# Decay attention in steps of four heads by one chunk, with a table of stage times

**Profile.** The page is one execution under the profiler, slowest core; times in us unless marked ns, Lnnn a source line. Parts: engine busy times, 40 slices in busy tenths (PEclk is TensorE's granted clock), DMA queues, the critical chain, the costliest instruction groups (busy, mean ns, idle before and its releaser), DMA issues.

```text
span 4126.4 us, 81753 instructions
## 1 busy us (share of the span) xinstructions
PE 3803.8 (92%) x25100; PEld 1995.3 (48%) x25100; DVE 3042.8 (74%) x6175; ACT 2708.6 (66%) x4866; POOL 1424.3 (35%) x1236
## 2 busy tenths in 40 slices
PE   5998898898894899999999999989999998999997
PEld 4777777777773333333333333333333333333333
DVE  4655645645653588888878888978888887888885
ACT  2444444444441388887668888767888875888885
POOL 3222222222221433334433333443333444333332
PEclk8999999999996599999889999989999998999998
DMA  1000000000002344444334444433444443444441
GB/s 27 8 15 9 8 16 9 8 16 9 8 11 48 55 64 64 64 63 68 63 60 64 63 61 64 69 63 63 64 64 62 65 69 57 63 61 61 61 63 32
DMA packets 159273, 191.89 MB, mean 47 GB/s; under 512 B 28384, under 2 KB 83296, under 8 KB 158832
## 3 DMA queue, kind: packets, MB, share of 16 engines
q1 hardware_dynamic: 150784, 184.52, 27.8%
q10 hardware_dynamic: 8048, 1.81, 0.2%
HBM read 23.66 MB, written 8.44 MB: 8 GB/s over the span
## 4 chain that ended last, share of the span: by engine, by line
PE 55%; issue 5%; DVE 4%; POOL 2%; ACT 1%; DMA 0%; SPq 0%; DVEq 0%; POOLq 0%; ACTq 0%
PE b_ps L1343 21%; PE b_ps L1372 17%; PE b_ps L1325 4%; PE b_ps L1416 3%; PE b_ps L1410 2%; PE b_ps L1396 2%; PE b_ps L1424 2%; DVE b_mx L1157 2%; PE b_ps L1403 2%; PE b_ps L1380 1%; ACT b_nrows L1268 1%; DVE b_hx L1140 1%; DVE b_stats L1127 0%; PE b_ps L1357 0%; DVE b_xi L1140 0%
## 5 line engine op out<-in xcount | busy, mean ns | idle before, releaser
L1157 DVE TENSOR_REDUCE b_mx<-b_ps 128x1 f32<-128x512 f32 x3072 | 1955.6, 684 | 366.1 <-PE b_ps L1343 344.9
L1236 ACT ACTIVATE b_prob<-b_ps 128x512 f32<-128x512 f32 x3072 | 1665.8, 595 | 400.7 <-PE b_ps L1357 390.9
L1343 PE MATMUL b_ps<-b_kst,b_qst 48*128 48x512 f32 x3072 | 1175.2, 462 | 75.0 <-DVE b_mx L1157 58.5
L1357 PE MATMUL b_ps<-b_qst,b_kst 50*128 50x512 f32 x3072 | 1167.1, 457 | 2.0 <-ACT b_prob L1236 2.0
L1343 PEld LDWEIGHTS b_ps<-b_kst,b_qst 48*128 48x128 f32 x3072 | 482.6, 191 | 967.8 <-DVE b_mx L1157 786.7
L1372 PE MATMUL b_ps<-b_prob,b_vaug 128*32 128x512 f32 x6144 | 849.4, 626 | 0.0
L1357 PEld LDWEIGHTS b_ps<-b_qst,b_kst 50*128 50x128 f32 x3072 | 482.9, 189 | 15.6 <-ACT b_prob L1236 12.1
L1074 POOL TENSOR_TENSOR b_qp<-b_qf,b_splitter 128x512 f32<-128x512 f32 x96 | 99.8, 1039 | 1128.7 <-ACT b_qf L1252 1128.7
L477 DVE TENSOR_TENSOR a_at<-a_ps,a_dec 128x512 f32<-128x512 f32 x256 | 176.3, 689 | 332.2 <-ACT a_dec L551 237.6
L547 ACT ACTIVATE a_absd<-a_ps 128x512 f32<-128x512 f32 x256 | 152.9, 597 | 401.7 <-PE a_ps L648 401.7
L657 PE MATMUL a_ps<-a_qm,a_phik 128*128 128x128 f32 x2048 | 289.7, 285 | 48.2 <-DVE a_at L477 33.2
(11 more groups left out here) (211 smaller groups left out, 5244.2 us busy)
## 6 DMA issues: line engine op xcount, KB each, us to landing
b_kst<-b_kp SPq DMA_DIRECT2D x576, 128.0 KB, 4.6
b_qst<-b_qp SPq DMA_DIRECT2D x576, 128.0 KB, 4.5
a_x<-in_x SPq DMA_DIRECT2D x16, 256.0 KB, 2.9
x_mid<-a_xn SPq DMA_DIRECT2D x16, 256.0 KB, 2.4
b_xi<-x_mid SPq DMA_DIRECT2D x16, 256.0 KB, 2.7
b_xo<-x_mid SPq DMA_DIRECT2D x16, 256.0 KB, 2.7
out<-b_hx SPq DMA_DIRECT2D x16, 256.0 KB, 2.6
a_modb<-mod_rows SPq DMA_DIRECT2D x16, 192.0 KB, 3.7
```

Source lines behind the costliest of these rows:

```text
L1157: ve.tensor_reduce(mx[s % 2][:, k // CH, k % CH:k % CH + 1], s1_bank[(PAIRS * s + k) % SRING], AX.X, ALU.max).then_inc(max_done.sem, 1)
L1236: ac.activation(prob[n % PRING][:, k % 4, :], s2_bank[(PAIRS * s + k) % SRING], ACT.Exp).then_inc(exp_done.sem, 1)
L1343: pe.matmul(s1_bank[(PAIRS * s + k) % SRING], qst[s % RING][rows, h % 4, c * P:(c + 1) * P].bitcast(FP32R), kst[s % RING][rows, h % 4, :]. ...
L1357: pe.matmul(s2_bank[(PAIRS * s + k) % SRING], kst[s % RING][rows, j, c * P:(c + 1) * P].bitcast(FP32R), qst[s % RING][rows, j, :].bitcast( ...
```

**Starting point.**

| | before |
|---|---|
| time, median of 3 runs | 4119.75 us (4116.9 to 4122.51) |
| the profiled execution | 4128.24 us, span 4126.4 us |
| PE, DVE, ACT, POOL busy | 3803.8, 3042.8, 2708.6, 1424.3 us |
| share of the span | 92%, 74%, 66%, 35% |
| mean granted clock of PE | 0.947 |

**Computes.**

```python
def _lion(phi_q, phi_k, v, lam):
    # out_i = sum_j prod_{t in (min(i,j), max(i,j)]} lam_t * (phi_q_i . phi_k_j) v_j
...
x_n = _ln(x, ln1_w, ln1_b)
q, k, v = (split(x_n @ w + b) for w, b in ((q_w, q_b), (k_w, k_b), (v_w, v_b)))
phi_q, phi_k = elu(q) + 1.0, elu(k) + 1.0
lam = maximum(sigmoid(x_n @ dec_w + dec_b), LAM_MIN)     # one decay per token and head
v_ext = concatenate([v, ones], axis=-1)                   # the last column is the denominator
out = _lion(phi_q, phi_k, v_ext, lam)
attn = out[..., :K] / maximum(out[..., K:], EPS)
x = residual + (attn @ o_w + o_b)
x2 = _ln(x, ln2_w, ln2_b)
return x + (gelu(x2 @ f1_w + f1_b, approximate=False) @ f2_w + f2_b)
```

**Modification.** A step (a unit) is now four heads of one chunk. Its scores are one product of 512 columns: the keys are masked by block of four heads, the queries by place in a block, and what both masks keep is one head. The decay differences of a unit are four products with a picked head and one product of 512 columns. Scores alternate between banks 0 and 1. All sums of a round are in bank 2, two blocks of heads side by side in it (16 rows each of a group of 32), so there are two rounds instead of four. The heads stand in another order in v, o_w and the block mask, for which their loads are split into finer ones. Every stage on every engine gets its planned time from a table.

```diff
-HEADS_FROM, HEAD_TIME = 33.7, 3.56
-DONE = HEADS_FROM + HEAD_TIME * LH
-TIMES = DONE + 33.1
+HALF = 39.045
+STARTS = {
+    "load": 9.05, "ln1a": 9.06, "rstd1": 10.97, "ln1b": 10.99, "h": 14.05, "ln2a": 15.51, "rstd2": 18.01, "ln2b": 18.02, "tr1": 18.63, "hob": 19.83,
...
+    "gelu1": 66.66, "f1_3": 68.5, "gelu2": 69.41, "f1_0": 69.87, "gelu0": 69.88, "gelu3": 71.47, "f2": 71.48, "y": 73.15, "xo": 76.76, "store": 76.77
+}
...
-        vaug = two("vaug", [P, CH, LH + 1, LW])
+        vaug = two("vaug", [P, CH, 2 * LH + 1, LW])
...
-        qm = two("qm", [P, 2, T])
-        absd, dec, at = two("absd", [P, 2, T]), two("dec", [P, 2, T]), two("at", [P, 2, T])
+        qm = two("qm", [P, LR, T])
+        km3 = two("km", [P, LR - 1, T])
+        km = [[km3[p][:, 0, :], km3[p][:, 1, :], km3[p][:, 2, :], llrep[p][:].rearrange("p c h k -> p (c h k)")] for p in range(2)]
+        absd, dec = two("absd", [P, 2, T]), two("dec", [P, 2, T])
+        at = hidden
...
+            for half in rounds:
+                for block in range(2):
...
+                    eng.dma_start(into[0], a["v_w"][:, cs].rearrange("p (r m k) -> p r m k", m=LR, r=2)[:, block], allow_slow_non_contiguous=True).then_inc(ld_const, 16)
...
+            def mask_queries(it, p, m):
+                ve.wait_ge(G.sem[p], G.at("phiq", it, p))
+                ve.tensor_scalar(qm[p][:, m, :], phiq[p][:], placemask[:, m:m + 1], None, ALU.mult).then_inc(V.sig(p, f"maskq{m}"), 1)
+
+            def mask_keys(it, p, r):
+                ve.wait_ge(G.sem[p], G.at("phik", it, p))
+                if r == LR - 1:
+                    ve.wait_ge(M.sem[p], M.at(last(M, ["ce1", "ce2"]), it, p))
+                ve.tensor_scalar(km[p][r], phik[p][:], rowmask[:, r:r + 1], None, ALU.mult).then_inc(V.sig(p, f"maskk{r}"), 1)
+
+            def weigh(it, p, i):
...
+                ve.wait_ge(M.sem[p], M.at(f"scores{i}", it, p))
+                ve.wait_ge(S.sem[p], S.at(f"dec{i}", it, p))
+                if i >= FC:
+                    ve.wait_ge(M.sem[p], M.at(f"intra{i - FC}", it, p))
+                ve.tensor_tensor(at[p][:, i % FC, :], bank(p, i % 2), dec[p][:, i % 2, :], ALU.mult).then_inc(V.sig(p, f"at{i}"), 1)
...
             def diff(it, p, i):
 
-                pe.wait_ge(S.sem[p], S.at(f"abs{i - 1}" if i else "etok", it))
-                for c in range(CH):
-                    cs = slice(c * P, (c + 1) * P)
-                    pe.matmul(bank(p, 3)[:, cs], pick[:, i, :], cum3[p][:, cs], start=True, stop=False, skip_group_check=True)
-                    ins = pe.matmul(bank(p, 3)[:, cs], cum3[p][:, cs], unpick[:, i, :], start=False, stop=True, skip_group_check=True)
-                ins.then_inc(M.sig(p, f"diff{i}"), 1)
+                r, cs = i // CH, slice(i % CH * P, (i % CH + 1) * P)
...
+                for m in blocks:
+                    pe.matmul(bank(p, 3)[:, m * P:(m + 1) * P], pick[:, LR * r + m, :], cum3[p][:, cs], start=(m == 0), stop=False, skip_group_check=True)
+                pe.matmul(bank(p, 3), cum3[p][:, cs], unpick[:, LR * r:LR * r + LR, :].rearrange("k m t -> k (m t)"),
+                          start=False, stop=True, skip_group_check=True).then_inc(M.sig(p, f"diff{i}"), 1)
 
             def scores(it, p, i):
 
-                pe.wait_ge(V.sem[p], V.at(f"at{i - 1}" if i else "r0", it))
-                pe.wait_ge(V.sem[p], V.at(f"mask{i}", it))
-                for c in range(CH):
-                    cs = slice(c * P, (c + 1) * P)
-                    ins = pe.matmul(bank(p, 0)[:, cs], phik[p][:, cs], qm[p][:, i % 2, cs], start=True, stop=True)
-                ins.then_inc(M.sig(p, f"scores{i}"), 1)
+                r, cs = i // CH, slice(i % CH * P, (i % CH + 1) * P)
+                if i < 2:
+                    pe.wait_ge(V.sem[p], V.at(last(V, ["s3", "r0"] + [f"maskq{m}" for m in blocks]), it, p))
+                else:
+                    pe.wait_ge(V.sem[p], V.at(f"at{i - 2}", it, p))
+                pe.wait_ge(V.sem[p], V.at(f"maskk{r}", it, p))
+                pe.matmul(bank(p, i % 2).rearrange("p (m t) -> p m t", m=LR), km[p][r][:, cs], qm[p][:, :, cs], start=True, stop=True).then_inc(M.sig(p, f"scores{i}"), 1)
 
             def inter(it, p, r):
...
-                        ins = pe.matmul(bank(p, 1 + r % 2)[:, cs], stp[p][:, n, r].rearrange("p g w -> p (g w)"), q[:, cs],
+                        ins = pe.matmul(bank(p, 2)[:, cs], stp[p][:, n, LH // 2 * r:LH // 2 * r + LH // 2, :].rearrange("p h w -> p (h w)"), q[:, cs],
                                         start=first, stop=False, skip_group_check=True)
...
             def intra(it, p, i):
-                g = i % 4
-                pe.wait_ge(V.sem[p], V.at(f"at{i}", it))
-                for c in range(CH):
-                    cs = slice(c * P, (c + 1) * P)
-                    ins = pe.matmul(bank(p, 1 + i // 4 % 2)[32 * g:32 * g + 32, cs], vaug[p][:, c, i:i + 2, :].rearrange("p h w -> p (h w)"),
-                                    at[p][:, i % 2, cs], start=False, stop=True, skip_group_check=True)
+
+                r, c = i // CH, i % CH
+                pe.wait_ge(V.sem[p], V.at(f"at{i}", it, p))
+                for m in blocks:
+                    at_slot = 2 * place(LR * r + m) + 1 - r % 2
+                    ins = pe.matmul(bank(p, 2)[32 * m:32 * m + 32, c * P:(c + 1) * P], vaug[p][:, c, at_slot:at_slot + 2, :].rearrange("p z w -> p (z w)"),
+                                    at[p][:, i % FC, m * P:(m + 1) * P], start=False, stop=True, skip_group_check=True)
                 ins.then_inc(M.sig(p, f"intra{i}"), 1)
```

More of the change, by code:

```diff
@@ L69, in sig, with at, all @@
         return self.sem[lane]
[L71 to L77, removed]
+    def at(self, name, it, lane=0):
+        return it * len(self.names) + self.place[name] + 2 + lane * len(self.names)
+    def all(self, it, lane=0):
+        return it * len(self.names) + 1 + lane * len(self.names)
     def start(self, eng):
-        for sem in self.sem:
-            eng.sem_inc(sem, 1)
+        for lane, sem in enumerate(self.sem):
+            eng.sem_inc(sem, 1 + lane * len(self.names))
 def modulation_phase(nc, a, mod_rows):
@@ L222, in decay_attention_phase @@
         x_loaded, x_stored = sems("x_loaded"), sems("x_stored")
[L223 to L245, removed]
@@ L246, in decay_attention_phase, with place, valued, in_time @@
-        N_CONST = 16 * (14 + 6 + 3 + 1)
+        units, rounds, blocks = range(LR * CH), range(2), range(LR)
+        def place(head):
+            block, m = head // LR, head % LR
+            return LH // 2 * (block // 2) + 2 * m + block % 2
+        def valued(p):
+            return vaug[p][:, :, 1:, :].rearrange("p c (h z) w -> p c h z w", z=2)[:, :, :, 0, :]
+        def in_time(stages):
+            return sorted(stages, key=lambda stage: STARTS[stage[0]])
+        def named(stages):
+            return [event for _, events in in_time(stages) for event in events]
@@ new lines, in decay_attention_phase @@
+        S = Steps(sems("scalar_steps"), named(
+            [(n, [n]) for n in ("xnT", "ez", "lnz", "e1t", "e2t", "etok", "attnT", "xn2T")]
+            + [("rqk", ["rq", "rk"]), ("eqk", ["eq", "ek"])]
+            + [(f"abs{i}", [f"abs{i}"]) for i in units] + [(f"exp{i}", [f"dec{i}"]) for i in units]
+            + [(f"un{r}", [f"un{r}"]) for r in rounds] + [(f"gelu{m}", [f"gelu{m}"]) for m in range(FC)]))
+        G = Steps(sems("gpsimd_steps"), named(
+            [(f"rstd{n}", [f"ln{n}rstd"]) for n in (1, 2, 3)] + [("h", ["h1", "h"]), ("xo", ["gy", "xo"])]
+            + [(n, [n]) for n in ("hob", "phiq", "phik", "qf", "qb", "x1f")]
+            + [(f"p{n}", [f"p{n}"]) for n in ("s1", "s2", "s3", "r2", "r1", "r0")]))
@@ new lines, in decay_attention_phase @@
+        M = Steps(sems("tensor_steps"), named(
+            [("tr1", ["tr1"]), ("qk", ["qT", "kT"]), ("dec_", ["dec"])]
+            + [(n, [n]) for n in ("v", "ct", "ce1", "ce2", "tok", "ktok", "F01", "F2G3", "G12", "back", "oproj", "tr2", "f2")]
+            + [(f"diff{i}", [f"diff{i}"]) for i in units] + [(f"sc{i}", [f"scores{i}"]) for i in units]
+            + [(f"intra{i}", [f"intra{i}"]) for i in units]
+            + [(f"{n}{r}", [f"{n}{r}"]) for n in ("inter", "turn") for r in rounds] + [(f"f1_{m}", [f"f1_{m}"]) for m in range(FC)]))
@@ L247, in decay_attention_phase, with last @@
+        def last(steps, events):
+            return max(events, key=lambda event: steps.place[event])
+        N_CONST = 16 * (3 + 7 + 2 + 8 + 6 + 12 + 1 + 1)
         block = ctx.enter_context(nc.Block())
-        def head_time(i):
-            return HEADS_FROM + HEAD_TIME * i
         def run(eng, stages):
[L256 to L260, removed]
+            stages = [(STARTS[name], stage) for name, stage in in_time(stages)]
+            early = [(t, s) for t, s in stages if t < HALF]
+            late = [(round(t - HALF, 3), s) for t, s in stages if t >= HALF]
@@ L292, in _ @@
```

(94 more changed lines are left out.)

372 lines of the change are left out of this document (181 added, 191 removed), and 15 rows, old and new, of the table STARTS.

**Effect.** The kernel now needs 6.2% less time.

The kernel takes 3862.34 us (3860.44 to 3873.67) beside 4118.32 us of the kernel before on the same chip: a ratio of 0.9384, 95% interval 0.9363 to 0.9405, or 256 us less. The profiled execution has a span of 3871.8 us.

The account below looks back on a forecast made before the run. TensorE was taken to bound the decay attention: its work falls some 24 us to 45, plus 7 idle and one for stalls, 53 us per entry; 23 less times 16, about 370 us, gives 3750 us, range 3660 to 3860.

Parts of the forecast that it names:

- Direction and the value products: Decay attention: faster, chance 0.96; value products into four row groups overlap at 0.05 us a record, saving 10 us an entry.
- TensorE's other savings: Decay attention, per entry: scores 18.1 to 14.4 us, decay products save 5.2, state products 9.5 to about 4.8, turning about 1.
- the step that failed: Decay attention: four subtracting decay products at 0.138 us each become one at half of 0.45, saving 5.2 us an entry.
- Idle time: TensorE in the decay attention: idle time should not shrink; 7 us an entry kept, one added for stalls.
- The rival: Decay attention: the stage table's fixed order makes engines wait in turn, 81 us an entry, 4200 us; slower given 0.03.
- The start: Start of the kernel: the finer weight loads may cost a few us.

**Why the prediction was right in direction and wrong in size.**

**Main cause of the outcome.** The change saved 256 us (4118 to 3862) because TensorE, which bounds the decay attention, lost 15.2 of its 67.9 us of work per batch entry (a unit is four heads of one chunk, 16 units to an entry) while its idle time did not grow (7.3 to 6.6 us), so that an entry passes every 59.3 us instead of 75.2. Two thirds of the saved work, 10.1 us, are the value products: the four of a unit now write four groups of 32 rows and overlap (0.36 instead of 0.99 us). With them put back into one group, the kernel took 3967 us. How much of the saving is kept depends on the second bank of scores and the order of stages: with all scores in one bank the kernel took 4036 us, with evenly spaced units 3988 us. Four groups alone in the old kernel gave 4105 us: busy time fell by 4.5 us an entry at a clock of 0.91 instead of 0.97, and idle time rose by 4.4. With one bank and one group together the new kernel took 4113 us. The costs of the three single changes to the new kernel overlap (105 + 174 + 126 is more than 256) and are not to be added. What in the old kernel lost the gain, its order or the make-up of its steps, no run shows.

**Direction and the value products: right.** TensorE was said to bound the stage, and the new value products to cost 0.05 us a record by overlap, read from the chain phase that does it already. The record costs 0.050 by the busy time of its group and 0.045 by the distance of starts (0.36 / 8). The forecast had both the old products (16.4 us an entry, against 16 times 0.99 = 15.8) and the new (6.4 against 5.8) 0.6 us too high, which cancels in the 10 us that they save. VectorE was to fall to 37 us an entry and is at 36.8 (497.07 of 800 us busy, times 59.3). The Trainium skill, "TensorEngine Tiling (Array Packing)", sections "Key Properties" and "Theoretical Speedup", says that different tiles of the array can load weights and multiply in parallel, up to four times as fast for 32 columns; the trace agrees, with a factor of 2.75 (0.99 / 0.36) here.

**TensorE's other savings: wrong, and the step that failed.** The prediction let TensorE fall by some 24 us an entry to 45; it fell by 15.2 to 52.7. The step that failed is the price of the decay, state and score products. It priced the old products by the busy time of their group over the count: 0.138 us for a subtracting decay product, so that four of them becoming one of 512 columns would save 5.2 us an entry. In that kernel adding and subtracting products alternate, each shows 0.22 us, and the next starts 0.055 to 0.06 us later. So the busy time of one kind also counted the time in which the other ran. The four cost about 0.23 us together, and the one that replaces them 0.22. With the pairs put back the kernel took 3863.6 us, unchanged. The same reading made the state products 9.5 us an entry, where four rounds of 1.34 us are 5.4, so halving them saved 2.7 and not 4.7. It made the scores 18.1, where sixteen times 1.04 are 16.6; and the product of 512 columns costs 0.95 a unit, not 0.90, so they saved 1.4 and not 3.7. Together these are 4.9 + 2.0 + 2.3 = 9.2 us an entry too much, or 147 us over 16 entries, more than the whole miss of 112 us (3750 forecast, 3862 measured). Part of it was hidden by luck: the forecast started from 69.1 us of work an entry, 1.2 above the 67.9 that the pace gives.

The Trainium skill, "TensorE: Matmul & The Clock Gate", section "Wait — 56ns, not 53.3ns?", gives 55.6 ns from start to start for 128 columns and 215.7 ns for 512 with the full clock. The trace agrees: 0.055 to 0.06 us between the old products, 0.21 to 0.22 for the new one. By it, as an estimate, four products of 128 columns cost 222 ns, about as much as one of 512.

**Idle time: nearly right.** It was to stay at 7 us, with 1 added for stalls; it is 6.6. That was no matter of course, since without the second bank of scores it is 13.7 and with evenly spaced units 11.0. The forecast kept the idle time of the old kernel because the engines are about equally full, not for anything in the new order, so that it came so near is in part luck. The 1.4 us below forecast give back 22 us over 16 entries.

**The rival** was an order that makes the engines wait for each other, at 4200 us. It did not come about, but its mechanism is real: an evenly spaced order costs 126 us, with 11.0 us of idle time an entry, and one bank of scores 174 us, with 13.7.

**The start: mis-sized.** The finer loads were to cost a few us. The first norm starts 15.1 us later (42.6 against 27.5); with the loads coarse again it starts at 27.9, and the kernel took 3852 us, 10 us less.

**What to carry to other kernels.**

Price a product by the distance from its start to the next one's, in a stretch where it stands as the kernel has it; a group's busy time over its count overstates whatever alternates with another group. If the groups add up to more than the engine was busy, some of them overlap: in 440 to 840 us of the old kernel they add up to 463 us, where TensorE was busy 363. Products that fill only 32 output rows were cheapest here when neighbours in the instruction stream write different groups of rows (0.36 instead of 0.99 us for the same eight records). Before counting on what that saves, look at the loop that comes next (in the old kernel scores, weighting, scores again through one bank, 2.4 us a head with 1.86 us of work): without a second bank and a fitting order, much of a saving on the bounding engine can turn into waits.

**What was not expected of the hardware.**

More idle time went with a lower granted clock in several runs, so that it was paid twice. With its value products in four groups, TensorE waited more in the old kernel (11.7 us of 75.1 an entry instead of 7.3) and its clock fell from 0.97 to 0.91 on average, that is, more of the time was spent at 1.2 rather than 2.4 GHz. The unchanged score products then took 104.6 instead of 95.2 us in 400 us. With one bank of scores in the new kernel the clock was 0.94, and the same products kept TensorE busy 56.1 instead of 52.7 us an entry. The other way round, the new kernel with its value products in one group, whose TensorE waited least (5.6 us), had a clock of 0.99, which took back a part of what the slower products cost. The clock does not follow idle time alone: with one bank and one group it was 0.98, at 11.3 us of idle time in 74.0. What sets it apart is not shown.
